# Graph attention on one core: when the gathers of a block may refill a buffer

**Trace summary.** The page is one execution under the profiler, slowest core; times in us unless marked ns, Lnnn a source line. Parts: engine busy times, 40 slices in busy tenths (PEclk is TensorE's granted clock), DMA queues, the critical chain, the costliest instruction groups (busy, mean ns, idle before and its releaser), DMA issues. The chain is left out here.

```text
span 6456.9 us, 61070 instructions
## 1 busy us (share of the span) xinstructions
PE 4643.9 (72%) x18703; PEld 3539.1 (55%) x18703; DVE 3245.1 (50%) x6711; ACT 2229.9 (35%) x4592; POOL 3176.3 (49%) x3351
## 2 busy tenths in 40 slices
PE   7677888888788888889999999455445444544555
PEld 5455656665566656668888888333333333333333
DVE  7577777777777777754554555222212221221221
ACT  5455555545555555455555555000000000000000
POOL 0266666666666666500000000566666666666666
PEclk9788888888888888889999999766666776766767
DMA  7676677667666776644545545333333333333333
GB/s 222 215 213 212 208 215 212 211 208 216 212 211 209 217 212 208 201 158 193 195 193 194 194 193 194 120 104 106 104 106 104 106 104 104 108 104 101 110 104 97
DMA packets 412236, 1081.36 MB, mean 167 GB/s; under 512 B 75045, under 2 KB 192862, under 8 KB 386820
## 3 DMA queue, kind: packets, MB, share of 16 engines
q0 software_dynamic: 213872, 657.55, 34.9%
q1 hardware_dynamic: 198036, 419.88, 18.0%
HBM read 788.01 MB, written 289.13 MB: 167 GB/s over the span
## 5 line engine op out<-in xcount | busy, mean ns | idle before, releaser
L1512 POOL DMA_INDIRECT msg_in<-msg_rows,msg_idx x1661 | 1590.7, 958 | 2115.1 <-POOLq L1113 1335.5
L844 POOL DMA_INDIRECT kvg<-kv_rows,src_idx x1661 | 1572.7, 947 | 1030.5 <-issue 498.2
L1574 PE MATMUL sum_ps_c<-msg_in,hot 128*128 128x256 f32 x3322 | 1113.8, 489 | 1192.4 <-DMA msg_in<-msg_rows,msg_idx 596.3
L1574 PEld LDWEIGHTS sum_ps_c<-msg_in,hot 128*128 128x128 f32 x3322 | 814.8, 250 | 1486.9 <-issue 1255.3
L1047 PE MATMUL sum_ps<-kvg,onehot 128*128 128x264 f32 x3322 | 999.9, 472 | 165.2 <-issue 100.9
L1530 DVE SCALAR_TENSOR_TENSOR result<-sums_c,x_in 128x256 f32<-128x256 f32 x119 | 50.2, 422 | 1884.2 <-ACT sums_c L1562 1677.4
L1047 PEld LDWEIGHTS sum_ps<-kvg,onehot 128*128 128x128 f32 x3322 | 782.4, 240 | 361.4 <-issue 190.2
L1562 ACT COPY sums_c<-sum_ps_c 128x256 f32<-128x256 f32 x119 | 44.3, 372 | 2346.3 <-remote 2091.7
L1037 PE MATMUL qe_ps<-q_win,onehotT 128*128 128x256 f32 x3322 | 610.4, 323 | 303.8 <-issue 150.0
L1037 PEld LDWEIGHTS qe_ps<-q_win,onehotT 128*128 128x128 f32 x3322 | 493.5, 215 | 434.1 <-issue 397.0
L1409 PE MATMUL big_ps<-w_hi,h_hi 128*128 128x512 f32 x1568 | 663.8, 423 | 0.0
(11 more groups left out here) (200 smaller groups left out, 4988.8 us busy)
## 6 DMA issues: line engine op xcount, KB each, us to landing
msg_rows<-msg SPq DMA_DIRECT2D x196, 1024.0 KB, 3.9
local_wide<-local_rows SPq DMA_DIRECT2D x119, 448.0 KB
kvg<-kv_rows,src_idx POOLq DMA_INDIRECT x1661
msg_in<-msg_rows,msg_idx POOLq DMA_INDIRECT x1661
kv_rows<-kv_two SPq DMA_DIRECT2D x48, 512.0 KB, 3.1
agg_rows<-sums SPq DMA_DIRECT2D x119, 132.0 KB
hT_win<-hT_rows SPq DMA_DIRECT2D x119, 128.0 KB
x_in<-x_rows SPq DMA_DIRECT2D x119, 128.0 KB
```

What stands on the lines that cost most here:

```text
L844: pool.indirect_dma_start(out=kv[u][:, t, 0:2 * D], out_offset=None, in_=kv_rows, in_offset=bass.IndirectOffsetOnAxis(ap=src_idx[:, i, t:t ...
L1512: pool.indirect_dma_start(out=msg[u][:, t, :], out_offset=None, in_=msg_rows, in_offset=bass.IndirectOffsetOnAxis(ap=msg_idx[:, i, t:t + 1 ...
L1574: last = nc.tensor.matmul(sum_ps[u][:, :], hot[u][:, t, :], msg[u][:, t, :], start=t == 0, stop=t == B - 1 and isinstance(i, int) and i == 0)
```

**Starting point.**

- time, median of 3 runs: 6449.95 us (6449.55 to 6456.07)
- the profiled execution: time, span: 6458.43 us, 6456.9 us
- mean granted TensorE clock: 0.814
- busy over the span: PE, DVE, ACT, POOL: 72%, 50%, 35%, 49%
- PE / DVE / POOL busy in 1000 to 1400 us (`attend`): 327.32 / 310.68 / 254.89 us of 400
- granted clock and DMA share in 1000 to 1400 us: 0.82, 0.70

**Reference program.**

```python
def _L0_gnn_ref(h, Wq, bq, Wk, bk, Wv, bv, Wo, bo, rows, cols):
    q = (h @ Wq + bq).reshape(n, HD, HEADS) * scaling
    k = (h @ Wk + bk).reshape(n, HD, HEADS)
    v = (h @ Wv + bv).reshape(n, HD, HEADS)
    s = jnp.einsum('edh,edh->eh', q[rows], k[cols])
    m = jax.ops.segment_max(s, rows, num_segments=n)
    e = jnp.exp(s - m[rows])
    z = jax.ops.segment_sum(e, rows, num_segments=n)
    attn = e / z[rows]
    out = jax.ops.segment_sum(attn[:, None, :] * v[cols], rows, num_segments=n)
    return out.reshape(n, -1) @ Wo + bo

def _L1_gnn_ref(h, norm, weight, gate_weight, src, dst, rel_type):
    all_msg = jnp.einsum('nf,rfo->rno', h, weight)
    msg = all_msg[rel_type, src] * norm
    gate = jax.nn.sigmoid(jnp.einsum('nf,rf->rn', h, gate_weight[..., 0])[rel_type, src])[:, None]
    return jax.nn.relu(jax.ops.segment_sum(msg * gate, dst, num_segments=n_nodes))

h = jnp.maximum(_layernorm(x), 0.0)
x = x + _L0_gnn_ref(h, Wq, bq, Wk, bk, Wv, bv, Wo, bo, src, dst)
h = jnp.maximum(_layernorm(x), 0.0)
x = x + _L1_gnn_ref(h, edge_weight1, weight, gate_weight, src, dst, edge_type_16)
```

**Patch.** In `attend`, TensorE raises a new semaphore, `half_done`, with the last matmul of the first half of an addition. The first 8 gathers of a block wait for `half_done` of the block that used the buffer; the other 6 wait for `agg_done`, as all did before. In `messages` and `collect`, semaphores that counted one step each are merged into others, with counts adapted (`inv0_got` and `xb_got` into `inv_got`, `below_got` into `low_local_got`); what is computed and its order stay.

```diff
@@ attend @@
-        agg_done, sums_got = sem("agg_done"), sem("sums_got")
+        half_done, agg_done, sums_got = sem("half_done"), sem("agg_done"), sem("sums_got")
...
                 u = i % RING
-                wait(pool, agg_done, i - 2)
-                pool.nop(nofuse=True)
                 for half in range(2):
+                    wait(pool, agg_done if half else half_done, i - 2)
+                    pool.nop(nofuse=True)
                     for t in halves_of(i)[half]:
                         pool.indirect_dma_start(
...
                 if half == 0:
+                    last.then_inc(half_done, 1)
                     return
@@ messages @@
-                nc.vector.tensor_scalar(inv[:, u, :], agg[:, u, D:AGG], TINY, None, ALU.max).then_inc(inv0_got, 1)
-                dve.wait_ge(inv0_got, i + 1)
+                nc.vector.tensor_scalar(inv[:, u, :], agg[:, u, D:AGG], TINY, None, ALU.max).then_inc(inv_got, 1)
+                dve.wait_ge(inv_got, 3 * i + 1)
                 nc.vector.reciprocal(inv[:, u, :], inv[:, u, :]).then_inc(inv_got, 1)
-                dve.wait_ge(inv_got, i + 1)
+                dve.wait_ge(inv_got, 3 * i + 2)
...
-                nc.vector.tensor_tensor(xb[:, :], xt[:, u, :], b_o[:, :], ALU.add).then_inc(xb_got, 1)
+                nc.vector.tensor_tensor(xb[:, :], xt[:, u, :], b_o[:, :], ALU.add).then_inc(inv_got, 1)
 
             def residual(i, j, u):
-                dve.wait_ge(xb_got, i + 1)
+                dve.wait_ge(inv_got, 3 * i + 3)
@@ collect @@
-            nc.vector.tensor_tensor(below[:, :], base[:, :], low_base[:, :], ALU.subtract).then_inc(below_got, 1)
-            dve.wait_ge(below_got, 1)
+            nc.vector.tensor_tensor(below[:, :], base[:, :], low_base[:, :], ALU.subtract).then_inc(low_local_got, 1)
+            dve.wait_ge(low_local_got, 1)
...
-            dve.wait_ge(low_local_got, 1)
+            dve.wait_ge(low_local_got, 2)
```

More of the change, by code:

```diff
@@ L1157, in messages @@
         agg_in = [sem(f"agg_in{u}") for u in range(2)]
-        inv0_got, inv_got, att_got, xb_got, x1_got = (sem("inv0_got"), sem("inv_got"), sem("att_got"), sem("xb_got"),
-                                                      sem("x1_got"))
+        inv_got, att_got, x1_got = sem("inv_got"), sem("att_got"), sem("x1_got")
         attT_put, attT_got, o_put = sem("attT_put"), sem("attT_got"), sem("o_put")
@@ L1474, in collect @@
         sum_done, sums_got, result_got = sem("sum_done"), sem("sums_got_c"), sem("result_got")
-        below_got, low_local_got = sem("below_got"), sem("low_local_got")
+        low_local_got = sem("low_local_got")
         block = ctx.enter_context(nc.Block())
```

**Outcome.** The edit cost 4.9% of the run time.

The changed kernel takes 6771.7 us (median of 8 runs, 6736.91 to 6793.66) against 6452.38 us before (8 runs, 6448.4 to 6456.44): 1.0486 times the time before, 95% interval 1.0462 to 1.0509. That is 319 us slower, where 3 us faster was predicted.

What follows compares the result with a forecast made beforehand. The prediction took VectorE and TensorE to bound attention at about 20.8 us a block, with slack on GpSimd. From 6450 us it took 2 to 3 us off, forecasting 6447 us, range 6434 to 6461 us.

Steps and rivals of the forecast that it cites:

- VectorE and TensorE alone set the pace, and GpSimd is not in this ring: Attention stage: exchange between VectorE and TensorE sets about 20.8 us a block; GpSimd issues 17.5 us, then stands 3.4 us.
- VectorE stands 4.0 us before the scan of the run list: Attention, before L897: VectorE stands still 191.5 us in 48 blocks, 4.0 us each, needing TensorE's transposes behind the addition.
- The gathers run ahead by the second half of an addition, 3.8 us: Attention, GpSimd: the gap before a block's first gather closes; gathers lead by 6/14 of 8.96 us, 3.8 us.
- Nobody needs the data sooner, so the steady part gives back 5 us at most: Attention: products waited 2.5 us in 48 blocks, 42.6 us over the stage, nearly all at its start; 5 us recoverable.
- the 3 us taken off the sum: Whole kernel: the forecast gain, 6450 us less 2 to 3 us, from the attention stage's steady part and start.
- The added semaphore, wait and nop and the merged semaphores cost nothing: Additions in attention fall on engines with slack; merged semaphores in later stages keep their order; no time added.
- The way to the other side: Attention: earlier gathers meet loads, stores, addition; 0.2 us a block, 24 us, giving 6474 us; over 0.2% slower: chance 0.12.

**Why the prediction was wrong.**

The prediction was 6447 us, practically no change, with a range of 6434 to 6461; 6772 was measured.

**The main cause.** While GpSimd's gathers are in flight, the other engines hear TensorE's semaphore signals late, often only when the gathers' queue has run empty. Before the change all gathers of a block waited for the whole addition. That wait kept a lull of about 3 us in the queue, and in it the short exchanges between TensorE and VectorE (transposes, scans, transposes back, expanded queries) ran without delay. With the first 8 gathers released at half of the addition, gathers are often in flight during these exchanges, and a signal then comes 2 us late or more, in the worst block 21 us. VectorE's stop before the first use of the transposes back grew from 37.0 to 249.9 us over the stage and that before the products from 7.6 to 196.9 us, while that before the scan fell from 461.7 to 376.2 us: 317 us in sum, against 319 us measured. Of the growth, 301 us lie behind the modelled end of the matmul that was waited for. With all gathers but those of the first three blocks left out, the signals came 0.01 us after the matmuls' ends, and the kernel took 6146 us on a chip where the kernel before took 6488. When GpSimd was made to wait, ahead of the early release, until the gathers of the block before had landed, 6496.74 us was measured on that chip; that wait also took back nearly all of the early start.

**VectorE and TensorE alone set the pace, and GpSimd is not in this ring.** This step failed, and the forecast with it. GpSimd's 17.5 us of issue and 3.4 us of standing per block were read as work and slack. But the end of the standing was itself set by the gathers: in a block of the trace of before, agg_done was heard 0.3 us after the last gather packet, though its matmul had ended 2.4 us before. Two extra gathers per block, 2.5 us of work that fits into the supposed slack, made the kernel 307 us longer (one run). Without gathers the ring of VectorE and TensorE alone takes 18.3 us a block, not 20.7 (one run, at a granted clock of 0.92 instead of 0.84).

**VectorE stands 4.0 us before the scan of the run list, for the transposes that TensorE does behind the addition.** Less than half right. Over the stage 285.7 of the 461.7 us before the scan, 2.4 us a block, lie behind the end of those transposes: that was the late signal. Without gathers the stop is 1.0 us a block (57.2 us in 55), in part by faster matmuls. The hint was in the row: 176.4 of the 191.5 us were ended by "remote", a releaser that the profile could not name, though the scan starts within 0.15 us of a change of the semaphore that TensorE alone raises, after each of its 115 stops.

**The gathers run ahead by the second half of an addition, 3.8 us.** True in about half of the blocks. In 39 the signal of the half is heard with that of the whole (0.15 us apart in the block at 1130 us, though the matmuls end 3.3 us apart), so that nothing moves. In 65 of 116 the first gather was issued before the addition had ended, 2.6 us before it in the median, and 43 of these 65 are among the 51 blocks that took 22 to 33 us.

**Nobody needs the data sooner, so the steady part gives back 5 us at most.** The first half was right: the products had waited 7.6 us in all from 300 us on, and there was nothing to gain. (The prediction counted up to 2660 us; in the trace of before the last product ends at 2744 us, and the rest adds nothing.) The conclusion that the change is then harmless was wrong: the 3 us taken off the sum stand against 319 us that it had no term for.

**The added semaphore, wait and nop and the merged semaphores cost nothing.** Right: with the signal raised and all 14 gathers waiting for the whole addition again, the kernel took 0.9992 to 1.0011 times the time before.

**The way to the other side** that was named, earlier gathers meeting other work, had the right direction at 0.2 us a block; measured were 2.7 us a block on average. Its suspects were wrong: it named loads, stores and the addition, not the signals. Whether writing into the buffer that is still being read adds something of its own was not isolated. There is little room for it: VectorE's idle time ahead of the matmuls' ends grew by 15 of the 317 us, and the last product of a block waited 124.2 us more, on a signal of matmuls that do not touch that buffer. The granted clock, 0.84 before and 0.80 after in 600 to 1600 us, is not the cause either; with the wait for the landing ahead of the early release it was 0.80 too, and the time was 0.1% above that of the kernel before.

**What to carry to other kernels.**

A gap in a GpSimd queue of gathers can be worth more than the earlier start: if TensorE and other engines pass short signals to and fro, place those exchanges in the gap, and measure before filling it. An engine's work and its standing always add up to the period, so standing alone is no proof of slack. Ask whether the event that ends the standing depends on that work; a small dummy load in the "slack" tells it in one run. And a wait that the profile ends by "remote" on a one-core kernel deserves a look at when the matmul ended that it is for.

**What the runs showed of the hardware.**

TensorE's signals come 0.01 us after the modelled end of the matmul when no gathers are in flight. With 14 gathers of 128 rows per block they come a median 2.6 us late at the end of an addition. With 22 gathers nearly in a row one came 14.5 us late (a transpose ended at 1149.28 us, heard at 1163.78) and one 21.3 us (expanded queries done at 1150.24, heard at 1171.53). VectorE's signals to TensorE are not late: 0.15 us from the end of the weighing to the first matmul, with gathers and without. Rows of 1 KB instead of 2 KB, with a DMA share of 0.42 instead of 0.70, change little in this (2.5 us late instead of 2.6). Where in the chip the signals wait, the runs do not show.

The Trainium skill's page "Perfetto Trace Analysis", section "Tensor Engine Instruction (MATMUL, LD_WEIGHTS)", says that a matmul's end in the profile is computed, and that the signal is sent only when PSUM has acknowledged the write, and then has to propagate. The trace agrees that the two are different moments: 0.01 us apart without gathers, 2.6 us with them.

The Trainium skill's page "SBUF — State Buffer", section "Who interferes with whom", says "DMA never contends with a compute engine.", of the ports of SBUF. The trace agrees for VectorE's products, which took a mean 1070 ns with the gathers and without them. It is no rule for the time of a kernel: leaving out the gathers cut VectorE's standing behind the ends of TensorE's matmuls from 295.4 to 12.3 us.
